# AdaLN layer with a dense and a routed FFN on 8 cores: the bf16 copy of W2 written by tiles 0 to 3, and the norm and transposes of tile 2 inside the first FFN

## The diff under test

W2: tile 0 loads all four slots with the cast, as before, but stores only slot 0 to the bf16 copy (four pieces, one for each round). Tile 1 loads slot 0 from the copy and slots 1 to 3 with the cast, and stores slot 1; tile 2 stores slot 2, tile 3 slot 3. From tile 4 on all come from the copy. So there are 40 loads with a cast in place of 16, and still 16 stores. In the tile that stores a slot, the next cast load into that slot waits for the store; the cast loads stand in POOL's order behind one another, and the store of round w stands on SP behind the loads and the transposing transfer of the same round.

Tile 2: its first norm stands on DVE ahead of `v_clip(0, 0)` instead of behind `v_h2(1)`; its transposes are done by PE, ahead of round 3 of tile 0, and copied by ACT, instead of by a transposing transfer.

```diff
@@ sync_program @@
             for w in range(4):
-                if t == 0:
-                    for l in range(4 * w, 4 * w + 4):
-                        w2_store(sp, l)
-                elif w:
-                    for l in range(4 * w, 4 * w + 4):
-                        w2_load(sp, 16 * t + l)
+                if w:
+                    for i in range(min(t, 4)):
+                        w2_load(sp, t, w, i)
                 if w == 1 and 0 < t and t + 1 < NT:
                     h2_transpose(sp, t + 1)
...
-                if w == 3 and t + 2 < NT:
+                if w == 3 and 0 < t and t + 2 < NT:
                     h1_transpose(sp, t + 2)
+                if t < 4:
+                    w2_store(sp, w, t)
             if t + 1 < NT:
-                for l in range(4):
-                    w2_load(sp, 16 * (t + 1) + l)
+                for i in range(min(t + 1, 4)):
+                    w2_load(sp, t + 1, 0, i)
...
+    def w2_store(sp, w, i):
+        sp.wait_ge(S[f"w2c{i}"], 16 * (4 * i + w + 1))
+        sp.dma_start(out=AP(w2s_h, 256 * E * (4 * w + i), [[2 * E, 128], [1, 2 * E]]),
+                     in_=w2r[:, i, :, :].rearrange("p a b -> p (a b)")).then_inc(S[f"w2s{i}"], 16)
+
+    def w2_load(sp, t, w, i):
+        sp.wait_ge(S["w2_free"], 16 * t + 4 * w + i - 3)
+        if t == i + 1 and w == 0:
+            sp.wait_ge(S[f"w2s{i}"], 64)
+        sp.dma_start(out=w2r[:, i, :, :].rearrange("p a b -> p (a b)"),
+                     in_=AP(w2s_h, 256 * E * (4 * w + i), [[2 * E, 128], [1, 2 * E]])).then_inc(S[f"w2_d{i}"], 16)
@@ gpsimd_program @@
         x_load(pool, 2)
-        for l in range(4, 16):
-            w2_cast_load(pool, l)
+        for w in range(1, 4):
+            for i in range(4):
+                w2_cast_load(pool, 0, w, i)
+        for i in range(1, 4):
+            w2_cast_load(pool, 1, 0, i)
         for t in range(1, NT):
             out_store(pool, t - 1)
             if t + 2 < NT:
                 x_load(pool, t + 2)
+            for w in range(1, 5):
+                for i in range(t + (w == 4), 4):
+                    w2_cast_load(pool, t + w // 4, w % 4, i)
...
-    def w2_cast_load(pool, l):
-        if l == 0:
+    def w2_cast_load(pool, t, w, i):
+        if t == 0 and w == 0:
             pool.wait_ge(S["wm_used"], 24)
-        if l >= 4:
-            pool.wait_ge(S["w2_free"], l - 3)
-            pool.wait_ge(S[f"w2s{l % 4}"], 16 * (l // 4))
-        pool.dma_start(out=w2r[:, l % 4, :, :].rearrange("p a b -> p (a b)"), in_=w2h[l]).then_inc(S[f"w2c{l % 4}"], 16)
+        else:
+            pool.wait_ge(S["w2_free"], 16 * t + 4 * w + i - 3)
+        if t == i and w:
+            pool.wait_ge(S[f"w2s{i}"], 16 * w)
+        pool.dma_start(out=w2r[:, i, :, :].rearrange("p a b -> p (a b)"), in_=w2h[4 * w + i]).then_inc(S[f"w2c{i}"], 16)
@@ pe_first @@
         mm.then_inc(S["zk_mm"], 1)
+        pe_h1(pe, 2)
         pe_w2(pe, 0, 3)
@@ pe_h1 @@
-            if t:
+            if t == 1:
                 pe.wait_ge(S["h2t_c"], 2)
+            if t == 2 and g == 1:
+                pe.wait_ge(S["zt_c"], 1)
+            bank = tpb[(3, 2)[g]] if t == 2 else tpb[g]
...
@@ pe_w2 @@
         for i in range(4):
-            k = 16 * t + 4 * w + i
-            if t == 0:
-                pe.wait_ge(S[f"w2c{k % 4}"], 16 * (k // 4 + 1))
+            if t <= i:
+                pe.wait_ge(S[f"w2c{i}"], 16 * (4 * t + w + 1))
             else:
-                pe.wait_ge(S[f"w2_d{k % 4}"], 16 * (k // 4 - 3))
+                pe.wait_ge(S[f"w2_d{i}"], 16 * (4 * (t - i - 1) + w + 1))
@@ v_first @@
         v_uv(v, 1)
+        v_norm1(v, 2)
         v_clip(v, 0, 0)
         v_clip(v, 0, 1)
...
         v_h2(v, 1)
-        v_norm1(v, 2)
         v_clip(v, 1, 0)
         v_uv(v, 2)
@@ a_first @@
                        AF.Copy).then_inc(S["zt_c"], 1)
+        a_h1(act, 2)
         a_h2(act, 1)
...
```

More of the change, by code:

```diff
@@ L174, in build_nc @@
     bout = [[psap[:, 4, :], psap[:, 5, :]], [psap[:, 6, :], psap[:, 7, :]]]
-    tpb = [psap[:, g, :].bitcast(BF16).rearrange("p (a b) -> p a b", a=8) for g in range(3)]
+    tpb = [psap[:, g, :].bitcast(BF16).rearrange("p (a b) -> p a b", a=8) for g in range(4)]
     pLAT = psap[0:24, 0, 0:T]
@@ L302, in gpsimd_program @@
         x_load(pool, 1)
-        for l in range(4):
-            w2_cast_load(pool, l)
+        for i in range(4):
+            w2_cast_load(pool, 0, 0, i)
         pool.wait_ge(S["sacol_mm"], 1)
@@ L427, in pe_h1 @@
             pe.wait_ge(S["xn_c"], 2 * t + g + 1)
-            if t:
+            if t == 1:
                 pe.wait_ge(S["h2t_c"], 2)
+            if t == 2 and g == 1:
+                pe.wait_ge(S["zt_c"], 1)
+            bank = tpb[(3, 2)[g]] if t == 2 else tpb[g]
             for c in range(8):
-                mm = pe.transpose(tpb[g][:, c, :], xnb[:, g, 128 * c:128 * (c + 1)], idb[:])
+                mm = pe.transpose(bank[:, c, :], xnb[:, g, 128 * c:128 * (c + 1)], idb[:])
             mm.then_inc(S["h1_mm"], 1)
@@ L602, in pe_route @@
                 pe.wait_ge(S["zt_c"], 1)
+                pe.wait_ge(S["h1_c"], 6)
             else:
@@ L653, in pe_w2 @@
                         mm = pe.matmul(bout[g][h], hid[:, w % 2, 2 * i + j, 128 * g:128 * (g + 1)],
-                                       w2r[:, k % 4, j, 512 * h:512 * (h + 1)],
+                                       w2r[:, i, j, 512 * h:512 * (h + 1)],
                                        start=(w == 0 and i == 0 and j == 0), stop=False)
@@ L751, in v_norm1 @@
         for g in range(2):
-            if 0 < t < 3:
+            if 0 < t < 4:
                 v.wait_ge(S["h1_mm"], 2 * t)
             elif t:
-                v.wait_ge(S[f"h1t{g}"], 16 * (t - 2))
+                v.wait_ge(S[f"h1t{g}"], 16 * (t - 3))
             v.tensor_scalar(xnb[:, g, :], xs[:, slot(t, g), :], mv[:, 0, g, 0:1], rst[:, 0, g:g + 1],
@@ L761, in v_uv @@
         for g in range(2):
-            if t < 2:
+            if t < 3:
                 v.wait_ge(S["h1_c"], 2 * t + 2)
             else:
-                v.wait_ge(S[f"h1t{g}"], 16 * (t - 1))
+                v.wait_ge(S[f"h1t{g}"], 16 * (t - 2))
         for c in range(8):
@@ L1091, in a_h1 @@
                 act.wait_ge(S["uv_c"], t)
-            act.activation(h1t[:, :, 128 * g:128 * (g + 1)], tpb[g], AF.Copy).then_inc(S["h1_c"], 1)
+            act.activation(h1t[:, :, 128 * g:128 * (g + 1)], tpb[(3, 2)[g]] if t == 2 else tpb[g], AF.Copy).then_inc(S["h1_c"], 1)
     def a_h2(act, t):
```

## The program it belongs to

```python
h = layernorm(x) * (1 + ca) + sa                 # ca, sa, ga, cb, sb, gb from silu(c) @ wmod
x1 = real(ifft(fft(h) * filt(D(h))))             # one filter for all tokens
bits = (sigmoid(x1 @ W_el + b_el) > 0.5)         # 24 bits per token, Golay-corrected
x = x + ga * (x1 + corrected(bits) @ W_le + b_le)
h = layernorm(x) * (1 + cb) + sb
r = clip(layernorm(h) @ router_W.T + router_b, -10, 10)
Z = top8(softplus(r)), normalised                # of 512 blocks
dyn = ((h . U_sel) * Z) @ V_sel * gamma
out = x + gb * (gelu(h @ W1.T) @ W2.T + dyn)     # W1 4096 x 1024, W2 1024 x 4096
```

## Baseline

| | |
|---|---|
| time, median of 3 runs | 1384.72 us (1382.41 to 1486.72) |
| the profiled execution | 1382.22 us; span of the slowest core 1381.2 us |
| PE busy | 1307.3 us, 95% |
| DVE, ACT, POOL busy | 762.4, 312.3, 51.7 us |
| TensorE's granted clock, means of the cores | 0.971 to 0.979 |
| chain of waits, share of the span | PE 83%, DMA 9%, DVE 4% |
| PE's waits for W2 in float32, all in tile 0 | 17.6 us, 9 times |
| PE's wait for uv of tile 2 | 6.1 us, once |
| DMA busy share, 0 to 210 us / 380 to 460 us | 0.95 to 1.03 / 0.50 |
| W2 load with a cast, store to the bf16 copy, load from it, issue to landing (medians) | 17.2, 8.9, 4.7 us |
| the store to the bf16 copy, between 240 and 300 us | 5.4 us |
| the norm of tile 1 on DVE (`v_norm1`) | 146.87 to 154.42 us, 7.55 us |

### Profiler output for the unedited kernel

The page is one execution under the profiler, slowest core; times in us unless marked ns, Lnnn a source line. Parts: engine busy times, 40 slices in busy tenths (PEclk is TensorE's granted clock), DMA queues, the critical chain, the costliest instruction groups (busy, mean ns, idle before and its releaser), DMA issues.

```text
span 1381.2 us, 21664 instructions; the slowest of 8 cores (1368.3 to 1381.2 us)
## 1 busy us (share of the span) xinstructions
PE 1307.3 (95%) x7773; PEld 747.3 (54%) x7773; DVE 762.4 (55%) x1747; ACT 312.3 (23%) x463; POOL 51.7 (4%) x100
## 2 busy tenths in 40 slices
PE   7998869699999999999969998999999999999997
PEld 1222624265656666666636565666656565656574
DVE  2527264756565757475635656475665655556421
ACT  1211243121212131312103121312121212222220
POOL 1011000000000000000000000000000000000000
PEclk9988989899999999999989999999999999999999
DMA  9899998446556464646494664646464647473644
GB/s 284 297 231 199 207 216 171 150 137 177 167 152 176 138 173 141 190 134 198 96 229 137 173 171 112 186 138 199 118 197 113 213 123 206 130 214 100 174 137 139
DMA packets 131067, 236.39 MB, mean 171 GB/s; under 512 B 82467, under 2 KB 82775, under 8 KB 126482
## 3 DMA queue, kind: packets, MB, share of 16 engines
q1 hardware_dynamic: 116528, 180.20, 44.9%
q0 software_dynamic: 13536, 54.21, 16.7%
q10 hardware_dynamic: 898, 0.59, 0.3%
HBM read 211.05 MB, written 25.24 MB: 171 GB/s over the span
## 4 chain that ended last, share of the span: by engine, by line
PE 83%; DMA 9%; DVE 4%; DVEq 1%; issue 1%; SPq 1%; ACT 0%; POOL 0%; ACTq 0%; POOLq 0%
PE ps L653 30%; PE ps L633 29%; PE ps L526 5%; DMA w2r<-W2T 4%; PE ps L668 4%; PE ps L611 4%; PE ps L614 4%; PE ps L586 2%; PE ps L583 2%; DMA w2r<-w2bf_scr 2%; DMA w2bf_scr<-w2r 2%; DMA xs<-wmod 1%; PE ps L558 1%; DVE st L740 1%; PE ps L587 1%
## 5 line engine op out<-in xcount | busy, mean ns | idle before, releaser
L653 PE MATMUL ps<-w2r,hid 128*128 128x512 bf16 x2048 | 465.2, 386 | 32.1 <-DMA w2r<-W2T 17.6
L633 PE MATMUL ps<-h2t,w1t 128*128 128x256 bf16 x4096 | 464.6, 274 | 1.3 <-ACT h2t L1097 1.3
L633 PEld LDWEIGHTS ps<-h2t,w1t 128*128 128x128 bf16 x4096 | 397.7, 98 | 63.3 <-issue 8.9
L653 PEld LDWEIGHTS ps<-w2r,hid 128*128 128x128 bf16 x2048 | 200.6, 99 | 281.2 <-issue 56.1
L1215 ACT ACTIVATE hid<-ps 128x512 bf16<-128x512 f32 x256 | 153.1, 598 | 411.2 <-PE ps L633 411.0
L793 DVE TENSOR_TENSOR tmp<-ps,qsb 128x512 f32<-128x512 f32 x32 | 22.1, 692 | 171.9 <-ACT qsb L1191 171.8
L767 DVE TENSOR_SCALAR h1t<-h1t,sacol 128x256 bf16<-128x256 bf16 x128 | 34.3, 343 | 129.7 <-DMA h1t<-xnb 127.5
L740 DVE BATCH_NORM_STATS2 st<-xs 128x6 f32<-128x512 f32 x128 | 79.1, 681 | 11.4 <-DMA xs<-x 7.0
L869 DVE TENSOR_TENSOR tmp<-ps,bcg 128x512 f32<-128x512 f32 x64 | 41.2, 686 | 55.9 <-PE ps L668 53.1
L1197 ACT ACTIVATE hls<-ps 128x512 f32<-128x512 f32 x32 | 19.1, 598 | 224.3 <-PE ps L614 224.3
L611 PE MATMUL ps<-wgc,h2t 128*128 128x512 bf16 x256 | 62.1, 386 | 1.5 <-ACT h2t L1097 1.5
(11 more groups left out here) (207 smaller groups left out, 887.4 us busy)
## 6 DMA issues: line engine op xcount, KB each, us to landing
w2r<-w2bf_scr SPq DMA_DIRECT2D x240, 512.0 KB, 4.7
xs<-x POOLq DMA_DIRECT2D x32, 512.0 KB, 5.5
out<-xs POOLq DMA_DIRECT2D x32, 512.0 KB, 3.0
w2r<-wmod SPq DMA_DIRECT2D x12, 1024.0 KB, 9.6
xs<-wmod SPq DMA_DIRECT2D x12, 1024.0 KB, 9.6
w1t<-W1T POOLq DMA_DIRECT2D x8, 1024.0 KB, 45.2
w2r<-W2T POOLq DMA_DIRECT2D x16, 512.0 KB, 17.2
w2bf_scr<-w2r SPq DMA_DIRECT2D x16, 512.0 KB, 8.9
```

Of the source, the lines that this page charges most:

```text
L633: mm = pe.matmul(psap[:, 2 + p % 2, T * j:T * (j + 1)], w1t[:, grp, c, o:o + 128], h2t[:, t % 2, c, :], start=(c == 0), stop=(c == 7))
L653: mm = pe.matmul(bout[g][h], hid[:, w % 2, 2 * i + j, 128 * g:128 * (g + 1)], w2r[:, k % 4, j, 512 * h:512 * (h + 1)], start=(w == 0 and i ...
```

## A guess before measuring

The prediction took PE to bound the kernel from tile 1 on, nearly without gaps. 7 us won before 274 us against 16 us lost in tiles 1 to 3 made 9 us slower than 1382.4 us: 1391 us, range 1377 to 1405.

## Measured

Run time went up by 1.9%.

The kernel takes 1409.69 us (median of 4 runs; before 1383.68 us beside them): 1.0186 times the time of before, 95% interval 1.0157 to 1.0215, some 26 us slower. The prediction was 1391 us, 1377 to 1405.

The account below looks back on a forecast made before the run.

Parts of the forecast that it names:

- A loss of 16 us: Tiles 1 to 3: PE waits for late W2, about 8 and 3 us in tile 1, 4 in tile 2, 1 in tile 3.
- a gain of 7 us in tile 0: Before 274 us: PE's 6.1 us wait for uv of tile 2 goes, with about 1 us of slow clock.
- Direction: Whole kernel: 9 us slower; chances 0.03 faster by over 2%, 0.92 within 2%, 0.05 slower by over 2%.
- The loss of tile 1, 11 us, from a store that stands on SP behind h2's transposes: Tile 1: late store delays the cast loads behind it; about 8 us in round 2, 3 more in round 3.
- The loss of tiles 2 and 3, forecast as 4 and 1 us: Tile 2: slot 2 wanted 1.8 us later, two casts remain, about 4 us lost; tile 3 about 1.
- little of the earlier W2 would reach the end: Tile 0: W2's round 1 comes earlier, but routing's second half waits for the clip behind tile 2's 7.55 us norm.
- the clip's matmul at 212 to 213 us: Tile 0's routing, second half: norm ends near 211, matmul starts near 212 to 213 us, as before at 212.99.
- The way to a time that is not slower, cast loads that land in 5 us in the quiet tiles: Tiles 1 to 3: at DMA share 0.5 only 4 us are lost; earlier round 1 gives 3 more: 1377 us.

Follow-up runs that it names:

- both halves: The whole change (W2 stores spread; tile 2's norm and transposes moved), with plain transfers for h1, h2, z: 1395.4 us, 1.0067 of the kernel before.
- The second half of the change alone: Only tile 2's norm and transposes moved, W2 as before, with plain transfers: 1376.68 us, 0.9947 of the kernel before.

## Afterwards

### Why the prediction was wrong

The main cause of the 26 us is the 24 cast loads (loads of float32 W2 that turn it into bf16) that the change adds in tiles 1 to 3. Their pieces reach PE late in the third and fourth of the four rounds in which a tile takes W2, rounds 2 and 3: those six rounds take 27.9 us more than the 6.9 us each of before (mean of the cores), while the first norm of tile 2 in its new place gains nothing up to the projection of tile 2. With W2 loaded as before and only the norm and the transposes of tile 2 moved, tiles 1 to 3 took 72.8 us each; with both halves 82.1, 77.5 and 74.8. (Both kernels moved h1, h2 and z by plain transfers in place of transposing ones; with transposing ones it is 83.5, 83.3 and 80.8.) Two terms of the forecast failed. A loss of 16 us was forecast and 27 came, since the forecast left out that the cast loads run beside transposing transfers; and a gain of 7 us in tile 0 was forecast and none came there.

- **Direction: right.** The forecast weighed a gain of 7 us in tile 0 against a loss of 16 us in tiles 1 to 3 and came to 9 us slower. The kernel is 26 us slower.

- **The loss of tile 1, 11 us, from a store that stands on SP behind h2's transposes: right in order and near in size, but not the only reason.** The store was issued at 319.95 us, behind the transposes, the cast loads at 323.73, and PE's round 2 waited for them twice. Tile 1 lost 8.4 us, or 10.7 against the 72.8 us of a tile without waits: 5.8 in round 2, where 8 were forecast, and 4.6 in round 3, where 3 were. With the stores of the copy put back into tile 0, and the cast loads of tiles 1 to 3 kept, round 2 had no wait left (6.9 us in tile 1, where it was 12.4). Yet tile 1 took 81.2 us there and 82.1 with the stores spread: the cast loads, now issued earlier, ran beside h2's transfers, which landed after 10.1 us in place of 2.7, PE's routing waited for those, and round 3 still took 10.1 us. So taking the store out of the way moves most of this loss to another place. (Both kernels moved h1, h2 and z by plain transfers.)

- **The loss of tiles 2 and 3, forecast as 4 and 1 us: the first step that failed.** They lost 10.5 and 8.0. The forecast took a cast load to land as the ones of tile 0 did (8.9 us, the next about 4 us apart) wherever it stands, and let round 3 be delayed only by the store chain. But in round 3 SP issues h1's two transposing transfers at the same time. On the slowest core the cast loads of tile 2's round 3 were issued at 420.4 and 421.1 us, the transposes from 418.5 on; PE waited 11.07 us and got the first piece at 438.5, the second cast load landed at 440.6; h1's transfers, which landed after 5.5 to 5.7 us in tiles 1 to 3 before, took 8.6, 11.5 and 13.7. With the transposing transfers replaced by plain ones of the same size, in the kernel before and in the changed one, the change costs 12.9 us in place of 25.7, round 3 of tile 2 takes 9.9 us in place of 15.2 and that of tile 3 8.3 in place of 13.6, while round 2 stays within 0.4 us of what it was. So nearly 13 of the 26 us need the transposing (the difference of two costs, each known to within 4 us). All three kinds of transposes were replaced together, so that it is h1's is read from the trace: in tile 2 the first cast load of round 3 landed within 0.2 us of the second of h1's transposes on all 8 cores, and h2's had landed 12 us or more, z's 38 us or more, before that cast load was issued.

- **What was left with plain transfers comes near what the forecast had summed:** tiles 1 to 3 lost 7.4, 4.7 and 2.0 us there, where 11, 4 and 1 were forecast. That the sums agree (14.1 and 16) is partly luck, since with the store's wait taken away 10 of the 14 us stayed.

- **The gain of 7 us in tile 0: the second step that failed; none came there.** The 6.1 us that PE waited for uv of tile 2 went, as said. W2 also came earlier in tile 0: from 130 to 290 us PE's wait for it fell from 19.7 to 13.4 us, mean of the cores. But VectorE now clips the routing's values behind the norm, and PE waits 7.7 us for that clip (mean; 6.2 to 8.9), so what W2 gives PE loses there. With the norm moved and W2 loaded as before (plain transfers) PE waited 19.1 us for W2 and only 1.5 for the clip; the sum of the two waits is 20.6 there and 21.1 in the changed kernel. The forecast had this row of work in the right order, and said that little of the earlier W2 would reach the end. It put the clip's matmul at 212 to 213 us, as before, since it let the weights bring uv 2 to 4 us sooner; uv ended at 207.6 us on the slowest core, where it was 206.8, and the matmul began at 216.2, 3.2 us later than on the slowest core of before. After the gap it ran at 1.2 GHz: this matmul group and the next took 3.57 and 3.19 us, before 1.89 each, which is 3.0 us more. These 6 us are about what the wait for uv had cost. The stretch to the projection of tile 1 grew by 5.1 us and the next shrank by 5.1. The second half of the change alone, with plain transfers, gained 3.7 us, 1.9 of them in tile 1.

- **The way to a time that is not slower, cast loads that land in 5 us in the quiet tiles: did not come.** The median landing in tiles 1 to 3 was 8.3, 7.6 and 8.0 us, and the DMA engines' share rose from 0.50 to 0.71 (380 to 460 us).

One rival was that VectorE holds the cast loads up. The Trainium skill, page "SBUF — State Buffer", section "SBUF: two separate sides", the passage on the trap in which VectorE blocks a DMA, says that a DMA issued from GpSimd can stall while VectorE runs its two-port modes, since its descriptors can't be written. By that rule round 3 would wait while VectorE is busy. The trace shows the opposite: in round 3 of tile 2 VectorE sat idle for 21.60 us before 438.29, waiting for h1t, while the cast loads took 18.0 and 19.6 us.

The Trainium skill, page "Advanced Engine Details and Errata", section "X-Bar Transpose (TRN2)", says that transposing DMAs are as fast as regular ones. The traces agree for transfers without a cast load beside them: h1's took 5.5 to 5.7 us against 5.6 to 6.0 plain. Beside cast loads they agree less: in tiles 2 and 3 h1's landed after 11.5 and 13.7 us as transposes, after 10.6 and 9.9 as plain transfers. The cast loads beside them differed more, 13.7 and 12.7 us against 9.5 and 8.2.

What stays open: why a transposing transfer and a cast load slow one another so. Pieces of 2 KB in place of 256 bytes left h1t at 7.9 to 9.2 us and round 3 within 0.9 us, so piece size is not the main part of what plain transfers do; what the transposing adds was not taken apart. Open too is whether the changed kernel, with its transposes moved away from the cast loads, would win: no run shows it. With plain transfers, h1's moved behind the store of round 3 did not win (1.0152 of before, against 1.0067), since uv then came late.

### What to carry to other kernels

A transfer's landing time holds for the company it was measured in: before moving loads into a new stretch, list what else is in flight there, transposing transfers above all, and look for a row where both run together. Work that is freed in one tile and spread over the next three must be followed through each in-order queue it joins, since a load that waits for a store is as late as whatever stands ahead of the store. Before such a wait is called the loss, take it away alone: here 10 of 14 us stayed, because the loads were also slow and slowed others. And where two waits lie on the same engine in a row, taking a piece of work from behind one and putting it ahead of the other can give back what it takes, as here.

### What the runs showed of the hardware

- Two cast loads from float32 (512 KB of bf16 each), in flight together with transposing transfers of 256 KB, took 18.0 and 19.6 us on the slowest core, and the second transposing transfer 18.0; the cast loads' queue held 61.3% of the DMA engines' time from 424 to 438 us, at 101 GB/s in all. With plain transfers the cast loads took 8.5 and 10.1 us there (core 0 in both).
- The cores differ much in this: tile 2 took 93.7 us on one core, 89.8 on the slowest over the whole run and 77.8 on another, with the same program; the spans of the cores lie between 1387.9 and 1406.8 us, before between 1368.3 and 1381.2.
- Plain transfers of h2 slow down beside cast loads too: 10.1 us in place of 2.7 in tile 1, with the cast loads issued as soon as PE freed the slots.
